# Decoder attention: another order of the step, whole V and O tiles, and plain float32 for 128-column blocks

## The chip, the cores and the metric

The kernel runs on one core of a Trainium2 chip. The metric is device time in microseconds (us) of one execution; a run is repeated, and the median counts.

## The reference, cut to what matters

A decoder layer on x of 16 x 256 x 512 in float32: causal self-attention with 16 heads of 128, a cross layer, a feed-forward layer, each with a residual and a layer norm. The change touches the first alone:

```python
q = jnp.einsum('bpd,hde->bphe', x, W_Q) + b_Q      # k and v alike
scores = jnp.einsum('bqhe,bkhe->bhqk', q, k) / ATTN_SCALE
scores = jnp.where(causal, scores, IGNORE)
attn = jax.nn.softmax(scores, axis=-1)
z = jnp.einsum('bkhe,bhqk->bqhe', v, attn)
out = jnp.einsum('bqhe,hed->bqd', z, W_O) + b_O
```

## The kernel before

**Split numbers.** Float32 operands are kept as two tiles of the type fp32r, a high part (ScalarE casts, the type keeps fewer bits) and a low part (VectorE subtracts the high part from the float32). `mm3` (L502 to L507) makes one product of three: high with high, high with low, low with high, into the same PSUM region. Nearly all of TensorE's work is such trios, at L505, L506 and L507.

**Tiling.** The attention runs over 4 groups of 4 heads; in a group over the 16 batches; in a batch over the 4 heads `h`. One (batch, head) is a step: 256 steps. The sequence of 256 is two tiles of 128 rows (`TPB`), and the 512 features are four chunks (`CH`).

- `queries_keys` projects one head's q or k: 4 chunks x 3 products of 256 columns, 24 for both.
- `scores` has two blocks for causality: queries 0 to 127 against 128 keys (128 columns), queries 128 to 255 against 256 keys (256 columns); 6 products.
- `transposes` turns the 384 columns of normalised probabilities, 3 products with the identity.
- `mix` is the product with V: 256 columns for the keys of tile 0, 128 columns for those of tile 1; 6 products.
- `values` makes V for a tile of 128 rows and all four heads of the group (12 products of 512 columns) and `outputs` adds z times W_O for one tile (12 products of 512 columns). Each is called in two halves (`HALVES`), and the transposes stand between the halves.

**Order.** Every engine's order is written out by hand in a function `attend(b)`. On TensorE a step is: scores of h; q and k of the next step; first half of an O tile (h = 0, 1, of the batch before) or of a V tile (h = 2, 3, of the next batch); transposes of h; the second half; `mix` of h. VectorE has, in a step: `row_max` (mask and row maximum, L1118), weight splits if any, q_lo, `normalise` (L1124 to L1127), k_lo, pt_lo (`pt_split`), adding an O tile or v_lo, z_lo. ScalarE: `exps`, q_hi, k_hi, pt_hi, weight splits, v_hi, z_hi. PSUM has one bank for each of q, k, V, O, scores, transposed probabilities and z, so a semaphore says each time that the readers are done.

**Weights.** Each group has 16 units of 128 x 512 in the order V (4), q and k of each head (8), O (4). They come through a ring of 4 buffers by DMA from SyncE's queue and are split by ScalarE (w_hi) and VectorE (w_lo, L1092), at steps that `SPLIT_LAST` and `SPLIT_FIRST` fix for the last batch of a group and the first of the next. GpSimd splits x, one batch ahead. Before the first step the kernel computes both V tiles of batch 0 and then q and k of head 0.

The program prints the functions that the diff touches:

## Time and profile before

| | |
|---|---|
| three runs | 2914.1, 2915.61, 2917.36 us; median 2915.61 |
| profiled execution, its span | 2912.4 us, 51448 instructions; no time outside the span is known for it |
| TensorE products | 2821.6 us, 97% |
| TensorE weight loads (PEld) | 2472.9 us, 85% |
| VectorE (DVE) | 1667.2 us, 57% |
| ScalarE (ACT) | 1154.5 us, 40% |
| GpSimd (POOL) | 404.5 us, 14% |
| attention | from 0 to about 1969 us |
| DMA | 106.21 MB, 36 GB/s over the span |

Product rows overlap: a product is in the pipeline for longer than the array needs for it. What TensorE spends on one is the distance from its start to the next start.

### The profile page before, as it was taken

How to read it: one execution, taken by the hardware profiler on the slowest of the kernel's cores; microseconds unless marked ns; L12 is line 12 of the kernel's file. 1: busy time of each engine (PE TensorE's matmuls, PEld its weight loads, DVE VectorE, ACT ScalarE, POOL GpSimd, SP SyncE). 2: the span in 40 equal slices, each digit the busy share in tenths (PEclk: the TensorE clock that was granted, in tenths of full speed). 3: DMA queues.
4: the chain of work that ended last, by engine and by line, in shares of the span. 5: the costliest groups of instructions: out<-in, count | busy, mean ns of one | idle time of the engine just before them, and what ended most of it. 6: DMA issues, size and time to landing. Idle time of an engine off the chain costs nothing.

```text
span 2912.4 us, 51448 instructions
## 1 busy us (share of the span) xinstructions
PE 2821.6 (97%) x17778; PEld 2472.9 (85%) x17778; DVE 1667.2 (57%) x4206; ACT 1154.5 (40%) x3038; POOL 404.5 (14%) x282
## 2 busy tenths in 40 slices
PE   7999999999999999999999999999899989999998
PEld 6888888888888888888888888878788877888886
DVE  5555555555555655555565565657677777444344
ACT  4444444444444544444454444435433322223231
POOL 2212111010010101101011010104422210000000
PEclk9999999999999999999999999999899999999999
DMA  3101111100001200000120000003200013000000
GB/s 128 49 33 49 33 33 62 42 27 18 20 25 33 70 18 21 24 18 27 33 71 19 18 27 18 20 26 101 87 29 29 14 36 84 29 15 14 14 14 29
DMA packets 45407, 106.21 MB, mean 36 GB/s; under 512 B 5169, under 2 KB 13617, under 8 KB 45105
## 3 DMA queue, kind: packets, MB, share of 16 engines
q1 hardware_dynamic: 45360, 105.62, 11.4%
q8 instruction: 26, 0.43, 0.1%
q14 instruction: 21, 0.16, 0.0%
HBM read 97.21 MB, written 8.39 MB: 36 GB/s over the span
## 4 chain that ended last, share of the span: by engine, by line
PE 67%; issue 21%; DVE 7%; ACT 4%; POOL 1%; DVEq 0%; DMA 0%; ACTq 0%; POOLq 0%
PE psum L505 21%; PE psum L507 20%; PE psum L506 20%; PE psum L554 3%; DVE probs L1127 2%; DVE q_lo L1096 1%; PE psum L615 1%; ACT q_hi L867 1%; DVE probs L1126 1%; ACT probs L882 1%; ACT z_hi L896 1%; DVE psum L1118 1%; DVE w_lo L1092 1%; PE psum L720 1%; ACT probs L880 0%
## 5 line engine op out<-in xcount | busy, mean ns | idle before, releaser
L507 PE MATMUL psum<-x_hi,w_lo 128*128 128x256 f32 x2048 | 580.1, 283 | 0.0
L505 PE MATMUL psum<-x_hi,w_hi 128*128 128x256 f32 x2048 | 579.6, 283 | 0.5 <-DVE w_lo L1092 0.5
L506 PE MATMUL psum<-x_lo,w_hi 128*128 128x256 f32 x2048 | 579.8, 283 | 0.0
L505 PEld LDWEIGHTS psum<-x_hi,w_hi 128*128 128x128 f32 x2048 | 392.6, 192 | 0.8 <-DVE w_lo L1092 0.7
L507 PEld LDWEIGHTS psum<-x_hi,w_lo 128*128 128x128 f32 x2048 | 392.8, 192 | 0.0
L506 PEld LDWEIGHTS psum<-x_lo,w_hi 128*128 128x128 f32 x2048 | 392.4, 192 | 0.0
L1096 DVE SCALAR_TENSOR_TENSOR q_lo<-psum,bias_all,q_hi 128x256 fp32r<-128x256 f32 x256 | 123.8, 484 | 307.8 <-ACT q_hi L867 307.8
L401 POOL CAST x_hi<-x_raw 128x1024 fp32r<-128x1024 f32 x63 | 67.8, 1076 | 1613.2 <-PE psum L507 1608.5
L806 PE MATMUL psum<-xt_hi,f_w 128*128 128x512 f32 x704 | 277.1, 394 | 7.9 <-DVE xt_lo L1231 6.2
L1133 DVE TENSOR_TENSOR pt_lo<-psum,pt_hi 128x384 fp32r<-128x384 f32 x256 | 142.7, 557 | 246.2 <-ACT pt_hi L889 246.2
L806 PE MATMUL psum<-xt_lo,f_w 128*128 128x512 f32 x704 | 275.6, 391 | 0.0
L889 ACT CAST pt_hi<-psum 128x384 fp32r<-128x384 f32 x256 | 122.7, 479 | 317.9 <-PE psum L554 317.9
L505 PE MATMUL psum<-w_hi,x_hi 128*128 128x512 f32 x512 | 214.0, 418 | 10.4 <-DVE w_lo L1092 8.6
L896 ACT ACTIVATE z_hi<-psum,bias_all 128x256 fp32r<-128x256 f32 x256 | 121.5, 475 | 239.9 <-PE psum L507 236.6
L505 PE MATMUL psum<-w_hi,z_hi 128*128 128x512 f32 x512 | 213.6, 417 | 1.9 <-DVE z_lo L1096 1.1
L880 ACT ACTIVATE probs<-psum,negmax 128x128 f32<-128x128 f32 x256 | 94.0, 367 | 280.6 <-DVE negmax L1118 280.6
L507 PE MATMUL psum<-w_hi,z_lo 128*128 128x512 f32 x512 | 202.8, 396 | 0.0
L507 PE MATMUL psum<-w_hi,x_lo 128*128 128x512 f32 x512 | 202.8, 396 | 0.0
L506 PE MATMUL psum<-w_lo,x_hi 128*128 128x512 f32 x512 | 202.7, 396 | 0.0
L506 PE MATMUL psum<-w_lo,z_hi 128*128 128x512 f32 x512 | 202.7, 396 | 0.0
L867 ACT ACTIVATE k_hi<-psum,bias_all 128x256 fp32r<-128x256 f32 x256 | 121.5, 475 | 147.8 <-PE psum L507 147.8
L1118 DVE CUSTOM_DVE_ANT_0 psum<-psum,mask 128x128 f32<-128x128 f32 (+1 forms) x512 | 172.0, 377 | 6.7 <-issue 6.0
(159 smaller groups left out, 6743.6 us busy)
## 6 DMA issues: line engine op xcount, KB each, us to landing
x_raw<-in_xT SPq DMA_DIRECT2D x64, 512.0 KB, 3.7
w_raw<-in_w_attn SPq DMA_DIRECT2D x64, 256.0 KB, 2.8
ctx_raw<-in_ctxT SPq DMA_DIRECT2D x32, 512.0 KB, 3.4
w_abs<-in_w_abs SPq DMA_DIRECT2D x64, 132.0 KB, 2.1
f_raw<-in_w_ffn SPq DMA_DIRECT2D x33, 256.0 KB, 3.0
acc<-in_x SPq DMA_DIRECT2D x16, 512.0 KB, 4.8
out<-y SPq DMA_DIRECT2D x32, 256.0 KB, 2.1
wgo_raw<-in_w_gate SPq DMA_DIRECT2D x1, 1024.0 KB, 4.9
```

The source lines that it names most:

```text
L505: pe.matmul(out_ap, lh, rh, start=first, stop=False, skip_group_check=True)
L506: pe.matmul(out_ap, lh, rl, start=False, stop=False, skip_group_check=True)
L507: return pe.matmul(out_ap, ll, rh, start=False, stop=last, skip_group_check=True)
L554: mm = pe.transpose(ps_pt[:, i * P:(i + 1) * P], probs[:, i * P:(i + 1) * P], ident[:, :])
L806: mm = pe.matmul(bank[f % 2 * 2 + m].rearrange("p (j n) -> p j n", j=2), w, x[:, :, c, :], start=(c == 0 and i == 0), stop=(c == CH - 1 an ...
L867: nc.scalar.activation((k_hi if part else q_hi)[:, :], (ps_k if part else ps_q)[:, 0:SEQ], ACT.Identity, bias=bias_of(b, part, h)).then_in ...
L880: nc.scalar.activation(probs[:, 0:P], ps_s[:, 0:P], ACT.Exp, bias=negmax[:, 0:1], scale=-1.0, accum_out=rowsum[:, 0:1])
L889: nc.scalar.copy(pt_hi[:, :], ps_pt[:, 0:KEYS]).then_inc(s_pthi, 1)
L896: nc.scalar.activation(z_hi[:, b.slot, h, :], ps_z[:, 0:SEQ], ACT.Identity, bias=bias_of(b, 2, h)).then_inc(s_zhi, 1)
L1096: nc.vector.scalar_tensor_tensor(out=out_ap, in0=ps, scalar=bias_ap, in1=hi_ap.bitcast(F32), op0=ALU.add, op1=ALU.subtract).then_inc(done, 1)
L1118: nc.vector.tensor_tensor_reduce(s, s, mask[:, SEQ - (qt + 1) * P:SEQ], -SCALE, 3e38, ALU.add, ALU.min, negmax[:, qt:qt + 1]).then_inc(s_m ...
L1133: nc.vector.tensor_tensor(out=pt_lo[:, :], in0=ps_pt[:, 0:KEYS], in1=pt_hi[:, :].bitcast(F32), op=ALU.subtract).then_inc(s_ptlo, 1)
```

## The change

1. **Order of the step.** `mix` of a step is issued in the step after it, between q and k of the one to come. The transposes stand last. `values` and `outputs` are whole tiles: V tile 1 of the batch at h = 0, O tiles of the batch before at h = 1 and 2, V tile 0 of the next batch at h = 3 (in the very last batch O tiles at h = 2 and 3).
2. **Plain float32 blocks.** The 128-column block of the scores is one product of float32 tiles q_all and k_all, and that of `mix` one of v_all and pt_all, in place of trios. ScalarE writes q_all, k_all and pt_all, VectorE v_all (whole V tile 1); high and low parts of q cover 128 columns instead of 256, those of pt 256 instead of 384, those of V one tile instead of two.
3. **Followers.** VectorE and ScalarE follow the new order: pt_lo and pt_hi first in a step, z after the queries of the next; weight splits at a step's end; the statistics of the last group at h = 3. Units are in the order q and k of head 0, V, the other q and k, O; the first scores come behind V tile 0 alone.

The diff, cut to its core:

```diff
-SPLIT_LAST = ((0, 1, 2), (3, 4, 5), (6, 7), (8, 9))
-SPLIT_FIRST = ((10, 11), (), (12, 13, 14, 15), ())
+UNIT_V, UNIT_O = 2, 12
+SPLIT_LAST = ((0, 1), (2, 3, 4, 5), (6, 7), (8, 9))
+SPLIT_FIRST = ((10, 11), (), (), (12, 13, 14, 15))
...
-                for qt in range(TPB):
-                    q = [x[:, qt * P:(qt + 1) * P] for x in (q_hi, q_lo)]
-                    k = [x[:, 0:(qt + 1) * P] for x in (k_hi, k_lo)]
-                    mm = mm3(ps_s[:, qt * P:qt * P + (qt + 1) * P], q, k, qt == 0, qt == TPB - 1)
-                mm.then_inc(s_scores, 1)
+                pe.matmul(ps_s[:, 0:P], q_all[:, :], k_all[:, :], start=True, stop=False, skip_group_check=True)
+                mm3(ps_s[:, P:KEYS], (q_hi[:, :], q_lo[:, :]), (k_hi[:, :], k_lo[:, :]), False, True
+                    ).then_inc(s_scores, 1)
...
-                for kt in range(TPB):
-                    v = [x[:, b.slot, kt, h * DH:(h + 1) * DH] for x in (v_hi, v_lo)]
-                    p = [x[:, 0:SEQ] if kt == 0 else x[:, SEQ:KEYS] for x in (pt_hi, pt_lo)]
-                    mm = mm3(ps_z[:, kt * P:SEQ], v, p, kt == 0, kt == TPB - 1)
-                mm.then_inc(s_z, 1)
+                mm3(ps_z[:, 0:SEQ], [x[:, b.slot, h * DH:(h + 1) * DH] for x in (v_hi, v_lo)],
+                    (pt_hi[:, :], pt_lo[:, :]), True, False)
+                pe.matmul(ps_z[:, P:SEQ], v_all[:, b.slot, h * DH:(h + 1) * DH], pt_all[:, :], start=False, stop=True,
+                          skip_group_check=True).then_inc(s_z, 1)
...
             def attend(b):
                 for h in range(GH):
                     scores(b, h)
-                    nb, nh = (b, h + 1) if h + 1 < GH else (b.next(), 0)
-                    if not (b.end and h + 1 == GH):
-                        queries_keys(nb, nh, 0)
-                        queries_keys(nb, nh, 1)
-                    for part in range(2):
-                        if h < TPB and not (b.start and b.first):
-                            outputs(b.prev(), h, part)
-                        if h >= TPB and not b.end:
-                            values(b.next(), h - TPB, part)
-                        if part == 0:
-                            transposes(b, h)
-                    mix(b, h)
+                    more = not (b.end and h + 1 == GH)
+                    if more:
+                        queries_keys(*step_after(b, h), 0)
+                    if not (b.start and b.first and h == 0):
+                        mix(*step_before(b, h))
+                    if more:
+                        queries_keys(*step_after(b, h), 1)
+                    if h == 0:
+                        values(b, 1)
+                    elif b.end:
+                        if h >= TPB:
+                            outputs(b.prev(), h - TPB)
+                    elif h <= TPB:
+                        if not (b.start and b.first):
+                            outputs(b.prev(), h - 1)
+                    else:
+                        values(b.next(), 0)
+                    transposes(b, h)
 
             over_groups(pe, attend)
+            mix(Batch(BATCH - 1, 0, GROUPS - 1), GH - 1)
             for tt in range(TPB):
-                for part in range(2):
-                    outputs(Batch(BATCH - 1, 0, GROUPS - 1), tt, part)
+                outputs(Batch(BATCH - 1, 0, GROUPS - 1), tt)
...
-                nc.scalar.activation((k_hi if part else q_hi)[:, :], (ps_k if part else ps_q)[:, 0:SEQ],
-                                     ACT.Identity, bias=bias_of(b, part, h)
+                ps, all_ap, hi_ap = (ps_k[:, 0:SEQ], k_all, k_hi) if part else (ps_q[:, P:SEQ], q_all, q_hi)
+                nc.scalar.activation(all_ap[:, :], (ps_k if part else ps_q)[:, 0:P], ACT.Identity,
+                                     bias=bias_of(b, part, h))
+                nc.scalar.activation(hi_ap[:, :], ps, ACT.Identity, bias=bias_of(b, part, h)
                                      ).then_inc(s_khi if part else s_qhi, 1)
...
+                nc.scalar.copy(pt_all[:, :], ps_pt[:, SEQ:KEYS])
+                nc.scalar.copy(pt_hi[:, :], ps_pt[:, 0:SEQ]).then_inc(s_pthi, 1)
...
+                    later_step = not (b.start and b.first and h == 0)
+                    more = not (b.end and h + 1 == GH)
+                    if later_step:
+                        pt_split(*step_before(b, h))
+                    if h == 0:
+                        v_split(b)
                     exps(b, h)
-                    if not (b.end and h + 1 == GH):
-                        nb, nh = (b, h + 1) if h + 1 < GH else (b.next(), 0)
-                        qk_hi(nb, nh, 0)
-                        qk_hi(nb, nh, 1)
-                    pt_split(b, h)
+                    if more:
+                        qk_hi(*step_after(b, h), 0)
+                    if later_step:
+                        z_split(*step_before(b, h))
+                    if more:
+                        qk_hi(*step_after(b, h), 1)
                     for u in SPLIT_FIRST[h] if b.first else ():
                         split_w(b.hg, u)
                     for u in SPLIT_LAST[h] if b.last and not b.end else ():
                         split_w(b.hg + 1, u)
-                    if h >= TPB and not b.end:
-                        v_split(b.next(), h - TPB)
-                    z_split(b, h)
                     if h == 1:
                         sum_abs(b)
...
+                if tt == 0:
+                    dve.wait_ge(s_vhi, after(b.all + 1))
+                    nc.vector.tensor_tensor(out=v_lo[:, b.slot, :], in0=ps_v[:, :], in1=v_hi[:, b.slot, :].bitcast(F32),
+                                            op=ALU.subtract).then_inc(s_vlo, 1)
+                else:
+                    dve.wait_ge(s_v, after(TPB * b.all + TPB))
+                    nc.vector.tensor_copy(v_all[:, b.slot, :], ps_v[:, :]).then_inc(s_vlo, 1)
...
+                    later_step = not (b.start and b.first and h == 0)
+                    more = not (b.end and h + 1 == GH)
+                    stats_too = isinstance(b.hg, int) and b.hg == GROUPS - 1 and not b.first and not b.end
+                    if later_step:
+                        pt_split(*step_before(b, h))
                     row_max(b, h)
-                    if isinstance(b.hg, int) and b.hg == GROUPS - 1 and not b.first:
-                        if 1 <= h <= TPB:
-                            row_stats_1(b.prev(), h - 1)
-                        elif h == GH - 1:
-                            keep_stats_1(b.prev())
-
-                    if b.first and not (h == 0 and b.start):
-                        for u in SPLIT_FIRST[h - 1] if h else SPLIT_LAST[GH - 1]:
-                            split_w(b.hg, u)
-                    if b.last and h and not b.end:
-                        for u in SPLIT_LAST[h - 1]:
-                            split_w(b.hg + 1, u)
-                    more = not (b.end and h + 1 == GH)
-                    nb, nh = (b, h + 1) if h + 1 < GH else (b.next(), 0)
-                    if more:
-                        qk_lo(nb, nh, 0)
+                    if h < TPB:
+                        v_split(b, h)
+                    elif b.end:
+                        if h == GH - 1:
+                            add_output(b.prev(), 0)
+                    elif not (b.start and b.first):
+                        add_output(b.prev(), h - TPB)
                     normalise(b, h)
                     if more:
-                        qk_lo(nb, nh, 1)
-                    pt_split(b, h)
-                    if h < TPB:
-                        if not (b.start and b.first):
-                            add_output(b.prev(), h)
-                    elif not b.end:
-                        v_split(b.next(), h - TPB)
-                    z_split(b, h)
+                        qk_lo(*step_after(b, h), 0)
+                    if stats_too and h == GH - 1:
+                        row_stats_1(b.prev(), 0)
+                    if later_step:
+                        z_split(*step_before(b, h))
+                    if more:
+                        qk_lo(*step_after(b, h), 1)
+                    if stats_too and h == GH - 1:
+                        row_stats_1(b.prev(), 1)
+                        keep_stats_1(b.prev())
+                    for u in SPLIT_FIRST[h] if b.first else ():
+                        split_w(b.hg, u)
+                    for u in SPLIT_LAST[h] if b.last and not b.end else ():
+                        split_w(b.hg + 1, u)
```

How the instructions stand. First TensorE, the end of a step and the start of the next in a batch with weights in place, before: `mix` and the scores follow each other.

```order
L505 MATMUL psum<-pt_hi,v_hi 128x256 [waits s_zlo,s_ptlo]
L506 MATMUL psum<-pt_lo,v_hi 128x256
L507 MATMUL psum<-pt_hi,v_lo 128x256
L505 MATMUL psum<-pt_hi,v_hi 128x128
L506 MATMUL psum<-pt_lo,v_hi 128x128
L507 MATMUL psum<-pt_hi,v_lo 128x128
L542 REGISTER_ALU
L505 MATMUL psum<-k_hi,q_hi 128x128 [waits s_klo]
L506 MATMUL psum<-k_lo,q_hi 128x128
L507 MATMUL psum<-k_hi,q_lo 128x128
L505 MATMUL psum<-k_hi,q_hi 128x256
L506 MATMUL psum<-k_lo,q_hi 128x256
```

After, on TensorE: the transposes and behind them the scores of the next step.

```order
L561 MATMUL psum<-ident,probs 128x128 [waits s_norm]
L561 MATMUL psum<-ident,probs 128x128 x2
L552 MATMUL psum<-k_all,q_all 128x128 [waits s_klo]
L516 MATMUL psum<-k_hi,q_hi 128x256
L517 MATMUL psum<-k_lo,q_hi 128x256
L518 MATMUL psum<-k_hi,q_lo 128x256
```

And `mix` of head 0, in the step of head 1, between the last product of the queries and the first of the keys:

```order
L518 MATMUL psum<-x_hi,w_lo 128x256
L516 MATMUL psum<-pt_hi,v_hi 128x256 [waits s_zlo,s_vlo,s_ptlo]
L517 MATMUL psum<-pt_lo,v_hi 128x256
L518 MATMUL psum<-pt_hi,v_lo 128x256
L572 MATMUL psum<-pt_all,v_all 128x128
L516 MATMUL psum<-x_hi,w_hi 128x256 [waits s_wlo]
```

Transposes and `mix` were in the same step with half a tile between them; now the scores and the queries lie between. VectorE in the step of head 0 or 1, before, from k_lo on (negmax rows belong to the row maximum):

```order
L1096 SCALAR_TENSOR_TENSOR k_lo<-psum,bias_all,k_hi 128x256
L1133 TENSOR_TENSOR pt_lo<-psum,pt_hi 128x384 [waits s_pthi]
L1143 ISA
L1144 ISA [waits s_o]
L1145 ISA [waits s_bo]
L1145 TENSOR_TENSOR acc<-psum,acc 128x512
L1096 ISA [waits s_zhi]
L1096 SCALAR_TENSOR_TENSOR z_lo<-psum,bias_all,z_hi 128x256
L1118 ISA psum,negmax<-psum,mask 128x128 [waits s_scores]
```

After, from k_lo of the step of head 0 through the step of head 1:

```order
L1111 SCALAR_TENSOR_TENSOR k_lo<-psum,bias_all,k_hi 128x256
L1152 TENSOR_TENSOR pt_lo<-psum,pt_hi 128x256 [waits s_pthi]
L1137 ISA psum,negmax<-psum,mask 128x128 [waits s_scores]
L1137 ISA negmax 128x1
L1137 ISA psum,negmax<-psum,mask 128x256
L1137 ISA negmax 128x1
L1127 ISA
L1128 COPY v_all<-psum 128x512 [waits s_v]
L1143 RECIPROCAL inv<-rowsum 128x2 [waits s_exp]
```

pt_lo went ahead of the row maximum, z_lo behind the normalising, and the copy v_all stands between the two, with `mix` of head 0 waiting for it (s_vlo above).

## Rows read from the trace of the kernel before

**Rows 1.** The page, section 1: busy us, share of the span, instructions.

```profile
PE 2821.6 (97%) x17778; PEld 2472.9 (85%) x17778; DVE 1667.2 (57%) x4206; ACT 1154.5 (40%) x3038; POOL 404.5 (14%) x282
```

**Rows 2.** Windows: length, busy us (instructions) per engine, granted clock, DMA share, GB/s.

```profile
0.00:57.20 57.20, 39.63 (x228) 34.16 (x229) 28.65 (x65) 24.81 (x61) 15.11 (x14) 0.94 0.50 163
57.20:1951.30 1894.10, 1881.24 (x12792) 1676.96 (x12791) 1070.26 (x3146) 824.55 (x2559) 252.70 (x151) 1.00 0.10 31
```

**Rows 3.** Timeline (start, length in us): first scores of batches 0, 1, 2, 15, 16, 18.

```profile
24.01 0.33 PE L505 MATMUL psum<-k_hi,q_hi 128*128 128x128 f32 x1 [1.14 <-DVE k_lo L1096]
57.21 0.28 PE L505 MATMUL psum<-k_hi,q_hi 128*128 128x128 f32 x1
87.42 0.28 PE L505 MATMUL psum<-k_hi,q_hi 128*128 128x128 f32 x1
...
479.20 0.27 PE L505 MATMUL psum<-k_hi,q_hi 128*128 128x128 f32 x1
509.40 0.28 PE L505 MATMUL psum<-k_hi,q_hi 128*128 128x128 f32 x1
571.57 0.28 PE L505 MATMUL psum<-k_hi,q_hi 128*128 128x128 f32 x1
```

**Rows 4.** Timeline of TensorE: scores of one step, then mix and the next scores.

```profile
1000.86 0.28 PE L505 MATMUL psum<-k_hi,q_hi 128*128 128x128 f32 x1
...
1007.59 0.31 PE L505 MATMUL psum<-pt_hi,v_hi 128*128 128x256 f32 x1
1007.74 0.28 PE L506 MATMUL psum<-pt_lo,v_hi 128*128 128x256 f32 x1
...
1007.98 0.22 PE L505 MATMUL psum<-pt_hi,v_hi 128*128 128x128 f32 x1
1008.03 0.28 PE L506 MATMUL psum<-pt_lo,v_hi 128*128 128x128 f32 x1
1008.15 0.27 PE L507 MATMUL psum<-pt_hi,v_lo 128*128 128x128 f32 x1
1008.26 0.28 PE L505 MATMUL psum<-k_hi,q_hi 128*128 128x128 f32 x1
...
1008.60 0.33 PE L505 MATMUL psum<-k_hi,q_hi 128*128 128x256 f32 x1
...
1009.00 0.28 PE L505 MATMUL psum<-x_hi,w_hi 128*128 128x256 f32 x1
```

**Rows 5.** Waits from 57.2 to 1951.3: total us, times, longest us.

```profile
PEld psum L554 <- DVE probs L1127: 44.5, 88, 1.7
```

**Rows 6.** Timeline of TensorE: plain float32 products, after the attention.

```profile
1969.08 1.06 PE L623 MATMUL psum<-wx_raw 128*128 128x128 f32 x8
```

**Rows 7.** Timeline of VectorE: a row maximum, and what starts right behind it.

```profile
1002.25 0.29 DVE L1118 CUSTOM_DVE_ANT_0 psum<-psum,mask 128x128 f32<-128x128 f32 x1
...
1002.84 1.29 DVE L1092 TENSOR_TENSOR w_lo<-w_raw,w_hi 128x512 fp32r<-128x512 f32 x2
```

**Rows 8.** Timeline: from the transposes to the low part that mix waits for.

```profile
1005.86 0.49 PE L554 MATMUL psum<-ident,probs 128*128 128x128 f32 x3
...
1006.39 0.48 ACT L889 CAST pt_hi<-psum 128x384 fp32r<-128x384 f32 x1 [1.10 <-PE psum L554]
...
1006.90 0.56 DVE L1133 TENSOR_TENSOR pt_lo<-psum,pt_hi 128x384 fp32r<-128x384 f32 x1 [0.93 <-ACT pt_hi L889]
```

**Rows 9.** Groups by form: busy us, mean ns, idle before and its releasers.

```profile
L1107 DVE TENSOR_TENSOR v_lo<-psum,v_hi 128x512 fp32r<-128x512 f32 x128 | 88.5, 691 | 128.3 <-ACT v_hi L874 128.3
...
L874 ACT CAST v_hi<-psum 128x512 fp32r<-128x512 f32 x128 | 75.1, 586 | 112.3 <-PE psum L507 112.3
...
L1358 DVE TENSOR_SCALAR f_neg<-f_raw,thr 128x512 f32<-128x512 f32 x33 | 15.8, 480 | 0.0
```

**Rows 10.** Timeline of the start.

```profile
8.58 0.77 PE L505 MATMUL psum<-w_hi,x_hi 128*128 128x512 f32 x1 [8.58 <-DVE w_lo L1092]
...
12.35 2.37 DVE L1092 TENSOR_TENSOR w_lo<-w_raw,w_hi 128x512 fp32r<-128x512 f32 x2 [2.11 <-ACT w_hi L860]
```

More of the change, by code:

```diff
@@ L523, in queries_keys, with values @@
                 project(ps_k if part else ps_q, part, h, b, s_k if part else s_q)
-            def values(b, tt, part):
+            def values(b, tt):
                 n = TPB * b.all + tt
-                if part == 0:
-                    pe.wait_ge(s_x, after(b.all + 1))
-                    pe.wait_ge(s_vlo, after(n))
-                for c in HALVES[part]:
+                pe.wait_ge(s_x, after(b.all + 1))
+                pe.wait_ge(s_vlo, after(n))
+                for c in range(CH):
                     if b.first:
@@ L535, in values @@
                     mm = mm3(ps_v[:, :], x, w, c == 0, c == CH - 1)
[L536 to L537 removed]
+                mm.then_inc(s_v, 1)
             def scores(b, h):
@@ L913, in _ @@
             act.wait_ge(s_primed, 2)
-            for tt in range(TPB):
-                v_split(Batch(0), tt)
             qk_hi(Batch(0), 0, 0)
@@ L1132, in pt_split @@
                 dve.wait_ge(s_pthi, after(n + 1))
-                nc.vector.tensor_tensor(out=pt_lo[:, :], in0=ps_pt[:, 0:KEYS], in1=pt_hi[:, :].bitcast(F32),
+                nc.vector.tensor_tensor(out=pt_lo[:, :], in0=ps_pt[:, 0:SEQ], in1=pt_hi[:, :].bitcast(F32),
                                         op=ALU.subtract).then_inc(s_ptlo, 1)
@@ L1184, in _ @@
             dve.wait_ge(s_primed, 2)
-            for tt in range(TPB):
-                v_split(Batch(0), tt)
             qk_lo(Batch(0), 0, 0)
```

69 lines of the change are left out of this document (36 added, 33 removed).

## The prediction

> **What bounds the kernel now.** I read the page first: TensorE is busy for 97% of the span [rows 1]. The windows then split the span: the attention steady state, from 57.2 to 1951.3 us, has TensorE busy for 1881 of 1894 us at a granted clock of 1.00 (2.4 GHz), while VectorE is busy for 57% and ScalarE for 44% [rows 2]. So only TensorE's own work, and the moments in which it waits, are worth anything. The time of a batch comes from the first score product of head 0: 13 batches take 391.78 us, 30.14 each; the first takes 33.20; the two around a change of head group take 62.17, which is 1.9 more than two ordinary ones [rows 3]. A step is one head of one batch. The step from 1000.86 to 1008.26 takes 7.40 us and its product with V waits at most hundredths: four such are 29.60, so an ordinary batch holds 0.54 us of waits [rows 4]. The waits view says which: weight loads for the transposes wait 44.5 us for the normalised rows [rows 5], and VectorE's low parts hold the product with V up.
>
> **The exchange of the 128-column blocks.** In a step, the product with V and the scores are twelve instructions from 1007.59 to 1009.00, 1.41 us [rows 4]. Six have 256 columns, six 128. The 128-column ones do not cost half: they start 0.11 apart, against 0.12 for 256 columns (the last three, from 1008.60, take 0.40 with the changeover) [rows 4]. Plain float32 is in the trace once: the four 128x128 products of L623 stand as eight loads and eight products, 1.06 us from the first start to the last end, each lasting 0.275; so starts are (1.06-0.275)/7 = 0.112 apart, and one plain product costs 0.22 [rows 6]. A three-part block costs 0.33. The new sequence is six at 0.12 and four at 0.112, 1.17, and I keep the 0.03 by which the first gap after a semaphore (0.15) exceeds 0.12 [rows 4]: 1.20, so 0.21 saved a step. Bounds: 0.17, if the changeover costs what it does now for each block apart, and 0.25.
> The Trainium skill, FP8 and Floating Point Precision, section TensorE Precision Notes, speaks against it: true FP32 makes four passes through the array, where FP32 with reduced precision is read in one. By passes, three against four, the exchange would lose; the rows have the loads setting the pace of small blocks, and the rival below prices the other reading.
>
> **The waits that go.** Transposes now stand last in a step, behind everything. Counting from S, the first score product: scores end at 0.58, queries at 2.02 (12 x 0.12), the V product of the step before at 2.62, keys at 4.06, the output or V tile (12 x 0.23) at 6.84. The normalised rows need: scores 0.8, row maximum 0.6 [rows 7], exponentials and scaling some 1.9, about 3.6 even behind another task. Slack 3 us: I take the whole 0.54 a batch away. The V product is fed by the transposes of the step before. Now its chain runs from the first transpose at 1005.86 over pt_hi at 1006.39 and pt_lo at 1006.90 to 1007.46 [rows 8]: 1.60 us. ScalarE has one more 128-column copy ahead (some 0.17 of pitch, by the slope between the 384- and 512-column casts of 0.48 and 0.59 [rows 8, 9]), and 256 instead of 384 columns to cast and subtract, which gives back 0.1 on each engine. So pt_lo is written at about S+1.2, the V product is due at S+2.02: slack 0.8. ScalarE's four activations for queries and keys, two of them new, lie in its 56% idle time: keys are out at S+4.06, k_lo by S+5.8, the next scores at 7.2. If that cover went, each new copy would cost its 0.3 in the chain.
>
> **The wait that comes.** The second V tile is no longer split ahead: its plain copy v_all is VectorE's, in the step of head 1, behind pt_lo and the row maximum, and the V product of head 0 waits for it in that same step. VectorE: pt_lo from S+0.76, its place free at 1.10, row maximum to 1.69 (0.59 from 1002.25 to 1002.84 [rows 7]), then 512 columns from PSUM. Bounds for the copy: 0.48, a one-input operation on SBUF [rows 9], and 0.69, a two-input one that reads PSUM [rows 9]; I take 0.69, since it too reads PSUM. Done at 2.38, and TensorE starts 0.13 after (pt_lo's end 1007.46 to 1007.59): 2.51 instead of 2.05. Wait 0.45 a batch; with 0.48 it is 0.24.
> The Trainium skill, VectorE: DVE Perf Modes, section Why PSUM operands drop a tier, puts float32 from PSUM at the single rate, the same end that I took; its two-rate case would give the other bound. What queues behind: nothing on TensorE is due, since z_hi, k_hi and the next transposes keep over 1 us.
> The first V tile is split in the step of head 0, written by about S+2.4, and the second V tile is due on TensorE at 4.06: free. The output tile is added in the step after it is computed, again by S+2.4, and the next one is due at 4.06: free. The statistics of the last group (two 0.69 us passes) move to the step of head 3, one between q_lo and k_lo, which has 1.4 us to its deadline, one behind k_lo: free.
>
> **Sum for an ordinary batch:** 4 x 0.21 + 0.54 - 0.45 = 0.93 us. For 62 batches: 57.7 us.
>
> **Changes of head group.** Weight splits stood between the row maximum and the normalising; now they stand at a step's end, where the latest consumer is pt_lo of the next. Four of them at 0.6 after k_lo (S+5.8) end at 8.2, near pt_lo's 7.9, and the V product is due at 9.2. I take the 1.9 us of each of the three changes away: 5.7 (bounds 0 and 5.7). The weights are read in another order, queries and keys of head 0 first, with the same DMAs in the same number on SP; GpSimd's instructions are unchanged.
>
> **The start.** Now both V tiles of batch 0 come first and the first scores are at 24.01 [rows 3]. TensorE begins at 8.58 [rows 10]. After: queries and keys from 8.58, 24 x 0.12 doubled while the clock is low, to 14.4; the sixth weight unit has its low part by 12.35+2.37 = 14.7 [rows 10]; V tile 0 until 17.2; scores at about 17.5. Then batch 0: a step with the second V tile 7.0, one without tile but with v_all's wait 6.3, one 5.8 (bound by k_lo), one with a V tile 7.2: batch 1 begins at 43.8, against 57.21. I count 12 us (bounds 4 and 14). **The end:** the outputs of batch 62 move into the last two steps; between 1951.3 [rows 2] and the next stage this fills a wait of TensorE: 1 us (0 to 2.5).
>
> **Sum:** 57.7 + 5.7 + 12 + 1 = 76.4. The span would be 2912.4 - 76.4 = 2836. The median of the runs is 2915.61, 3.2 above that span; I keep this distance: **2839 us**. The stage behind attention stays as it is.
> Its own range, from the bounds: block exchange 0.04 x 4 x 64 = 10 either way, the copy 13 less, groups and start up to 14 more, so 2816 to 2865.
>
> **Rivals.**
> The V product waits in every step: it stands only 2.02 us behind the scores, and its chain crosses TensorE, ScalarE and VectorE. If pt_lo comes 1.0 us later than I reckon (extra copies at 0.37 each, semaphores), 0.2 us a step remain: 256 x 0.2 = 51, which gives 2890. For it: that chain is 1.60 us long now and something was always between. Against: 0.8 of slack. Chance 0.12.
> Start and group changes give nothing, since DMAs or the low clock bound them: 2839 + 18 = 2857. Inside my range; chance 0.13.
> Passes, not loads, set the price of a 128-column block. A pass alone shows as 0.055 (1007.98 to 1008.03, its load already made [rows 4]); three are 0.17, a plain product 0.22. The exchange then costs 0.05 a block instead of gaining; 512 x 0.05 = 26 lost and 54 not gained: 2839 + 80 = 2919, no change. This is the reading by which the skill's four passes would decide. Against: the 0.11 spacing in rows 4. Chance 0.04.
> Slower: in the stream a plain product loads four times at 0.11, 0.44 instead of 0.22: 512 x (0.44 - 0.33) = 56 lost and 54 not gained, 2839 + 110 = 2949. It decides from 0.37 a block on, where the 76 us are used up. For it: L623 repeats one tile as both operands, a mild case. Against: eight loads for four products there. Chance 0.04.
> The forecast keeps 0.67.
>
> **How the numbers follow.** About 0.2% (6 us) is what a measurement of this kernel can tell from no change. The forecast, the start rival and the rival of the waits are all faster: 0.92, of which I leave 0.01 to an unseen wait; faster 0.91, same 0.04, slower 0.05. The range reaches from 2816, all favourable bounds together, to 2876, which takes in the start rival and half of the waits one.
>
> **What would show it.** After: a step of 7.15 to 7.2 us between first score products, a head-1 step 0.45 longer; L552 and L572 with 512 rows each at 0.112 apart; no wait for probs; a wait of TensorE for v_all in 64 places; first scores at 17.5, batch 1 at 44; an ordinary batch of 29.2. Wrong if steps of heads 0, 2 and 3 stay above 7.3, if pt_lo ends a wait in them, or if plain products start more than 0.15 apart.

## The result, and the profile after

The changed kernel takes 2836.47 us (median of 4 runs, 2835.13 to 2837.33), the kernel before 2916.42 us in the same comparison (2914.1 to 2917.36). The ratio is 0.9726, 95% interval 0.9712 to 0.974: 80 us or 2.7% less. 2839 us was forecast.

The page of the changed kernel, section 1, in the columns of [rows 1]:

```profile
PE 2737.5 (97%) x17266; PEld 2445.7 (86%) x17266; DVE 1545.4 (55%) x4206; ACT 1213.4 (43%) x3742; POOL 395.6 (14%) x282
```

TensorE has 512 instructions fewer, two a step, and is still busy for 97%. ScalarE has the new copies, VectorE shorter subtractions. The windows (columns as in [rows 2]), cut at the first scores of batch 1 and of the last step:

```profile
0.00:45.73 45.73, 33.12 (x204) 30.73 (x205) 26.98 (x62) 25.00 (x70) 15.46 (x14) 0.96 0.61 204
45.73:1872.90 1827.17, 1801.77 (x12289) 1651.44 (x12288) 942.73 (x3145) 882.58 (x3250) 246.41 (x151) 1.00 0.10 33
```

TensorE stands idle for 25 us in the long stretch. Its waits from 45 to 1890 us say for what (total us, times, longest):

```profile
PE psum L516 <- DVE v_all L1128: 21.3, 62, 0.3
PE psum L516 <- DVE pt_lo L1152: 1.6, 2, 1.1
PE psum L517 <- issue: 1.3, 2, 0.8
...
PE psum L552 <- issue: 1.1, 2, 0.6
```

The wait for the normalised rows [rows 5] is gone, and the wait for v_all has come, once a batch, as forecast. (The two waits for pt_lo are in the last steps, behind 1872.90.) This view counts a wait from the modelled end of the product before, so 0.34 here is more in the distance of the starts, as the rows below show. The timeline of TensorE, with the first scores of batches 0, 1, 2, 15, 16 and 18 (those of [rows 3]) and of the last batch:

```profile
16.94 0.38 PE L552 MATMUL psum<-k_all,q_all 128*128 128x128 f32 x2
...
45.73 0.39 PE L552 MATMUL psum<-k_all,q_all 128*128 128x128 f32 x2
...
74.80 0.39 PE L552 MATMUL psum<-k_all,q_all 128*128 128x128 f32 x2
...
452.66 0.39 PE L552 MATMUL psum<-k_all,q_all 128*128 128x128 f32 x2
...
482.08 0.39 PE L552 MATMUL psum<-k_all,q_all 128*128 128x128 f32 x2
...
542.16 0.39 PE L552 MATMUL psum<-k_all,q_all 128*128 128x128 f32 x2
...
1852.43 0.39 PE L552 MATMUL psum<-k_all,q_all 128*128 128x128 f32 x2
```

From batch 2 to batch 15 are 13 batches in 377.86 us, 29.07 each, against 30.14 before and 29.21 forecast. Two steps of one batch, of heads 0 and 1, show what they are made of:

```profile
1009.10 0.39 PE L552 MATMUL psum<-k_all,q_all 128*128 128x128 f32 x2
1009.24 0.36 PE L516 MATMUL psum<-k_hi,q_hi 128*128 128x256 f32 x1
...
1016.22 0.39 PE L552 MATMUL psum<-k_all,q_all 128*128 128x128 f32 x2
...
1018.11 0.28 PE L518 MATMUL psum<-x_hi,w_lo 128*128 128x256 f32 x1
1018.74 0.38 PE L516 MATMUL psum<-pt_hi,v_hi 128*128 128x256 f32 x1 [0.34 <-DVE v_all L1128]
...
1023.92 0.39 PE L552 MATMUL psum<-k_all,q_all 128*128 128x128 f32 x2
```

A step of head 0 is 7.12 us (1009.10 to 1016.22); before, a step with hardly a wait in it was 7.40 [rows 4]. Head 1's is 7.70: the last product of the queries starts at 1018.11, and the product with V 0.63 later, not 0.12. VectorE in the same stretch names the cause:

```profile
1016.99 0.42 DVE L1152 TENSOR_TENSOR pt_lo<-psum,pt_hi 128x256 fp32r<-128x256 f32 x1 [2.34 <-ACT pt_hi L900]
1017.33 0.29 DVE L1137 CUSTOM_DVE_ANT_0 psum<-psum,mask 128x128 f32<-128x128 f32 x1
...
1017.92 0.69 DVE L1128 COPY v_all<-psum 128x512 f32<-128x512 f32 x1
```

pt_lo is ready at 1017.41, 0.8 before TensorE wants it; v_all ends at 1018.61, and the product starts 0.13 later. And VectorE had been idle for 2.34 us before pt_lo. In the last 0.9 of them the V tile was complete (its last product starts at 1015.65 and is shown for 0.40), which is room enough for a copy of 0.69.

**Where the 77 us between the two profiled spans went** (2912.4 and 2835.2): start, up to the first scores of batch 1: 57.21 - 45.73 = 11.5. Batches 1 to 62: from 1872.4 (57.21 to 1929.60) to 1806.7, 65.7. Last batch and the outputs behind it, up to the first product of the next stage (1969.08 and 1890.02): 1.9. What follows took 1.8 more. Together 77.2, but for rounding.

### The profile page after: what moved, and what is told of

Its sections match the earlier page's. It is cut to its first block, busy times and chain, and to the rows that moved or that the text cites. A ratio compares the mean times of both kernels' runs of the same rounds, so it can differ in the third digit from the quotient of the medians.

```text
span 2835.2 us, 51056 instructions
## 1 busy us (share of the span) xinstructions
PE 2737.5 (97%) x17266; PEld 2445.7 (86%) x17266; DVE 1545.4 (55%) x4206; ACT 1213.4 (43%) x3742; POOL 395.6 (14%) x282
## 4 chain that ended last, share of the span: by engine, by line
PE 71%; issue 20%; DVE 6%; ACT 2%; POOL 1%; DMA 0%; DVEq 0%; POOLq 0%; ACTq 0%
PE psum L516 21%; PE psum L517 21%; PE psum L518 21%; PE psum L561 3%; PE psum L572 2%; PE psum L552 2%; DVE psum L1137 1%; DVE v_all L1128 1%; PE psum L623 1%; ACT pt_hi L900 1%; DVE y_raw L1403 1%; PE psum L728 1%; DVE y_raw L1397 0%; DVE negmax L1137 0%; DVE xn L1275 0%
## 5 line engine op out<-in xcount | busy, mean ns | idle before, releaser
L516 PE MATMUL psum<-x_hi,w_hi 128*128 128x256 f32 x2048 | 600.8, 293 | 8.5 <-DVE w_lo L1107 8.5
L517 PE MATMUL psum<-x_lo,w_hi 128*128 128x256 f32 x2048 | 580.1, 283 | 1.3 <-issue 1.3
L516 PEld LDWEIGHTS psum<-x_hi,w_hi 128*128 128x128 f32 x2048 | 392.3, 192 | 8.5 <-POOLq L403 8.5
L517 PEld LDWEIGHTS psum<-x_lo,w_hi 128*128 128x128 f32 x2048 | 392.6, 192 | 1.7 <-issue 1.7
L1152 DVE TENSOR_TENSOR pt_lo<-psum,pt_hi 128x256 fp32r<-128x256 f32 x256 | 108.7, 424 | 519.2 <-ACT pt_hi L900 519.2
L899 ACT COPY pt_all<-psum 128x128 f32<-128x128 f32 x256 | 68.4, 267 | 496.0 <-PE psum L561 495.9
L1111 DVE SCALAR_TENSOR_TENSOR k_lo<-psum,bias_all,k_hi 128x256 fp32r<-128x256 f32 x256 | 123.9, 484 | 236.2 <-ACT k_hi L878 236.2
L516 PE MATMUL psum<-w_hi,z_hi 128*128 128x512 f32 x512 | 201.9, 394 | 2.3 <-DVE z_lo L1111 1.1
L517 PE MATMUL psum<-w_lo,z_hi 128*128 128x512 f32 x512 | 201.3, 393 | 0.0
L516 PE MATMUL psum<-w_hi,x_hi 128*128 128x512 f32 x512 | 201.1, 393 | 0.0
L517 PE MATMUL psum<-w_lo,x_hi 128*128 128x512 f32 x512 | 201.0, 393 | 0.0
L876 ACT ACTIVATE k_all<-psum,bias_all 128x128 f32<-128x128 f32 x256 | 94.4, 369 | 185.8 <-PE psum L518 185.7
L1481 DVE TENSOR_TENSOR hid<-psum,sig 128x512 f32<-128x512 f32 x88 | 60.8, 691 | 200.6 <-ACT sig L1081 200.6
```

What stands on the lines that cost most here:

```text
L516: pe.matmul(out_ap, lh, rh, start=first, stop=False, skip_group_check=True)
L517: pe.matmul(out_ap, lh, rl, start=False, stop=False, skip_group_check=True)
L876: nc.scalar.activation(all_ap[:, :], (ps_k if part else ps_q)[:, 0:P], ACT.Identity, bias=bias_of(b, part, h))
L899: nc.scalar.copy(pt_all[:, :], ps_pt[:, SEQ:KEYS])
L1111: nc.vector.scalar_tensor_tensor(out=out_ap, in0=ps, scalar=bias_ap, in1=hi_ap.bitcast(F32), op0=ALU.add, op1=ALU.subtract).then_inc(done, 1)
L1152: nc.vector.tensor_tensor(out=pt_lo[:, :], in0=ps_pt[:, 0:SEQ], in1=pt_hi[:, :].bitcast(F32), op=ALU.subtract).then_inc(s_ptlo, 1)
```

## The experiments

The theory: the exchange of blocks brings most of it, about 0.21 us a step; the order takes one wait away and brings another of the same size, which is avoidable; start and changes of head group give the rest. The rivals: the order brings the gain; it is pt_lo, not v_all, that TensorE waits for; the remaining excess at a change of group comes from the weight splits. Every time below is a median, beside runs of the kernel before on the same chip (2915.15 us for experiments 1 to 4, 2915.55 for 5, 7, 8 and 10, 2915.82 for 6, 9 and 11). The changed kernel had 2916.42 beside it, so a difference to it has about a microsecond of uncertainty on top of the scatter of the runs.

**1. The blocks alone.** The order of the kernel before, with the changed kernel's 128-column blocks:

```diff
-                for qt in range(TPB):
-                    q = [x[:, qt * P:(qt + 1) * P] for x in (q_hi, q_lo)]
...
+                pe.matmul(ps_s[:, 0:P], q_all[:, :], k_all[:, :], start=True, stop=False, skip_group_check=True)
+                mm3(ps_s[:, P:KEYS], (q_hi[:, :], q_lo[:, :]), (k_hi[:, :], k_lo[:, :]), False, True
+                    ).then_inc(s_scores, 1)
```

> The kernel before in its own order (half tiles of V and O, the product with V in its own step), with nothing changed but the 128-column blocks: both in plain float32, v_all copied by VectorE in its old place. If the weight loads set the price of those blocks, as the prediction has it, each step loses 0.21 to 0.25 us as in the changed kernel (its step went from 7.40 to 7.12 us), the wait before the transposes stays (0.54 us a batch): 255 x 0.21 to 0.25 = 54 to 64 us less, 2853 to 2863 us. If four passes of the columns set it, the step is dearer: above 2920 us. If the step became shorter through the order and not through the exchange, no more than 10 us go: above 2905 us.

Measured: 2859.83 us, ratio 0.981 (0.9794 to 0.9826), 55 us less. First scores of heads 0, 1 and 2 of a batch and of the next batch:

```profile
909.01 0.28 PE L547 MATMUL psum<-k_all,q_all 128*128 128x128 f32 x1
916.29 0.28 PE L547 MATMUL psum<-k_all,q_all 128*128 128x128 f32 x1
923.45 0.28 PE L547 MATMUL psum<-k_all,q_all 128*128 128x128 f32 x1
...
938.16 0.28 PE L547 MATMUL psum<-k_all,q_all 128*128 128x128 f32 x1
```

A step with hardly a wait takes 7.16 (916.29 to 923.45) in place of 7.40: the exchange is worth 0.24 a step in the old order too. A batch takes 29.23 (the mean of the 13 from batch 2 to 15; the one shown has 29.15) in place of 30.14. That is 0.91, a little less than four times 0.24, so the waits stay and are 0.05 longer. Four times 0.24 for 62 batches would be 60 us; 55 show between the first scores of batches 1 and 63, since the waits take 3 back and the first two changes of head group take 0.6 each. Batch 1 begins 1.4 later than before (58.61 against 57.21).

**2. The order alone.** The changed kernel with trios back in both blocks, and both V tiles split into high and low parts (diff 1 reversed, and `v_split(b, h)` on ScalarE for heads 0 and 1).

> The changed kernel with trios of fp32r again in the 128-column blocks, so that only the order is left: whole V and O tiles, product with V a step later, Q and K first at the start. Expected from the measured rows: start and end 12 us less, changes of group 1 us less, a batch 0.54 us less for the wait before the transposes and 0.12 less for whole tiles, and 0.6 more for the wait on the second V tile (v_lo on VectorE behind pt_lo and the row max), so nearly nothing a batch: 12 to 20 us less, 2896 to 2904 us. The rival that the order brought most of the gain has it below 2875 us. With the run of the plain blocks alone the two differences should add to the 80 us of the whole change, within 6.

Measured: 2888.34 us (2885.96 to 2891.68), ratio 0.9907 (0.9891 to 0.9924), 27 us less, more than expected. The largest of its waits from 45 to 1850 us, and the first scores of heads 0 and 1 and of the next batch:

```profile
PE psum L512 <- DVE v_lo L1119: 18.2, 60, 0.3
```

```profile
918.24 0.31 PE L512 MATMUL psum<-k_hi,q_hi 128*128 128x128 f32 x1
925.58 0.31 PE L512 MATMUL psum<-k_hi,q_hi 128*128 128x128 f32 x1
...
948.14 0.31 PE L512 MATMUL psum<-k_hi,q_hi 128*128 128x128 f32 x1
```

A batch takes 29.90, 0.24 less than before: the waits cancel, and each step is 0.06 shorter (7.34 against 7.40), where I had put 0.03 for whole tiles. The twelve products of a whole tile take 2.75 here (930.47 to 933.22); cut in two by the transposes they took 2.87 (1004.47 to 1005.86 and 1006.11 to 1007.59). Some of that 0.12 is lost again in the blocks around. A batch's 0.24 would make 15 us; 12.7 show between batches 1 and 63, since the changes of head group are dearer here. The start gives 8.5 (batch 1 at 48.75). The profiled execution was this kernel's slowest and is only 23 us shorter than the one before, so the other 4 us of the 27 are in no trace. The two halves add to 82 us, the whole change is 80: they add up nearly, and the exchange is two thirds of the gain.

**3. The V copy first on VectorE.**

```diff
+                    if h == 1:
+                        v_split(b, 1)
                     if later_step:
                         pt_split(*step_before(b, h))
                     row_max(b, h)
-                    if h < TPB:
-                        v_split(b, h)
+                    if h == 0:
+                        v_split(b, 0)
...
```

> The changed kernel with the copy of the second V tile first in VectorE's step of head 1, ahead of pt_lo and the row max, where the engine stands idle for about 2 us and the tile is complete. If the wait of TensorE for v_all is what makes the step of head 1 longer (7.71 against 7.12 us), that step falls to 7.12: 63 x 0.59 = 37 us less than the changed kernel, 2798 to 2803 us, and no wait for VectorE before the product with V is left. If it is pt_lo that is late and the copy only ends last by chance, the wait stays at 0.2 us or more and 25 us or less go: 2811 or more. If the copy delays the row max so that the transposes wait, nothing or less is gained.

Measured: 2797.68 us, ratio 0.9597 (0.9581 to 0.9613); 38.8 us less than the changed kernel. First scores of two batches in a row:

```profile
871.63 0.28 PE L552 MATMUL psum<-k_all,q_all 128*128 128x128 f32 x1
...
878.74 0.28 PE L552 MATMUL psum<-k_all,q_all 128*128 128x128 f32 x1
885.86 0.28 PE L552 MATMUL psum<-k_all,q_all 128*128 128x128 f32 x1
...
900.08 0.28 PE L552 MATMUL psum<-k_all,q_all 128*128 128x128 f32 x1
```

All steps are 7.11 to 7.12, a batch 28.45. No wait on v_all is left in its trace: the copy's place was the wait, and pt_lo was not late. Batches 1 to 62 give 37.6 of the 39 us, the start 2.0 (batch 1 at 43.73).

**4. The V copy on ScalarE**, behind pt_hi of the step of head 1:

```diff
+                    if h == 1:
+                        act.wait_ge(s_v, after(TPB * b.all + TPB))
+                        nc.scalar.copy(v_all[:, b.slot, :], ps_v[:, :]).then_inc(s_vlo, 1)
...
-                    dve.wait_ge(s_v, after(TPB * b.all + TPB))
-                    nc.vector.tensor_copy(v_all[:, b.slot, :], ps_v[:, :]).then_inc(s_vlo, 1)
...
```

> The changed kernel with the copy of the second V tile on ScalarE, behind pt_hi of the step of head 1, VectorE free of it. ScalarE is idle there for 1.1 us ahead of the exponentials, and a cast of such a tile takes it 0.60 us, so the copy should end before TensorE comes to the product: 2798 to 2803 us, as with the copy moved forward on VectorE. If ScalarE is late with it or with the exponentials behind it, the step of head 1 stays above 7.12 us: 2805 to 2836 us.

Measured: 2794.87 us (2793.07 to 2796.01), ratio 0.959 (0.9574 to 0.9606). The batches are as long as in experiment 3 (28.48); the start is a microsecond shorter (batch 1 at 42.73 against 43.73), which is within the scatter of the start seen below.

**5. The plain product doubled.** The first line of `scores` is issued twice.

> The changed kernel with the plain float32 product of the scores' 128-column block issued twice (it starts the block anew, so the result is the same): 256 products more, two weight loads and two matmuls each. If such a product costs the stream what its rows show, 2 x 0.112 us, this adds 256 x 0.224 = 57 us: 2890 to 2898 us, and a step of 7.34 us. If four passes of 128 columns set it, as the Trainium skill has it (FP8 and Floating Point Precision, section TensorE Precision Notes), a product would take 0.213 us by its columns (4 x 128 at 2.4 GHz), nearly the same, so this run does not tell the two apart by itself; it tells whether the product's price stands in the stream in full, and not behind loads or waits: with half of it hidden the time is 2865 us.

Measured: 2882.52 us, ratio 0.989 (0.9875 to 0.9905), 46 us more than the changed kernel, where 57 were expected. First scores of heads 0, 1 and 2 of batch 15:

```profile
461.03 0.28 PE L552 MATMUL psum<-k_all,q_all 128*128 128x128 f32 x1
468.37 0.28 PE L552 MATMUL psum<-k_all,q_all 128*128 128x128 f32 x1
476.08 0.28 PE L552 MATMUL psum<-k_all,q_all 128*128 128x128 f32 x1
```

Head 0's step is 7.34, 0.22 longer, the full price of a plain product. Head 1's is 7.71, as long as ever: there the product disappears in the wait for v_all. The copy stands behind the row maximum, which reads the scores, but the row maximum stands behind pt_lo, and that chain starts at the transposes: pt_lo starts at 469.14, 0.77 behind the step's first product, as in the changed kernel. 192 steps of 0.225 are 43 us. A wait on a fixed chain absorbs work put in front of it. Some 3.5 us more lie at the first two changes of head group (3.0 and 4.6 in excess of three ordinary batches, where the changed kernel has 2.3 and 1.8); at the second, TensorE stood for 1.99 us, and its granted clock was 0.52 from 1004.3 to 1007.3. The start, a microsecond shorter than the changed kernel's, takes part of that back.

**6. Loads or passes.** On the kernel of experiment 4, the 256-column block of the scores is plain float32 as well. The unsplit copies of Q and K are 256 columns wide for it. The splits of Q and K are still made, and no product uses them:

```diff
-                pe.matmul(ps_s[:, 0:P], q_all[:, :], k_all[:, :], start=True, stop=False, skip_group_check=True)
-                mm3(ps_s[:, P:KEYS], (q_hi[:, :], q_lo[:, :]), (k_hi[:, :], k_lo[:, :]), False, True
-                    ).then_inc(s_scores, 1)
+                pe.matmul(ps_s[:, 0:P], q_all[:, 0:P], k_all[:, 0:P], start=True, stop=False, skip_group_check=True)
+                pe.matmul(ps_s[:, P:KEYS], q_all[:, P:SEQ], k_all[:, :], start=False, stop=True,
+                          skip_group_check=True).then_inc(s_scores, 1)
...
```

> The kernel with the V copy on ScalarE (2794.9 us), with the scores' second block, 128 rows by 256 columns, as one plain float32 product too, in place of its trio of fp32r (the splits of Q and K are still made, and not used there; the unsplit copies are 256 wide). It tells what sets the price of a plain product. The trio takes 0.12 us an instruction, 0.36. If a plain product is two load-and-multiply pairs whatever its columns, it takes 2 x 0.12 = 0.24 us, each step loses 0.12 us, and 30 us go: 2765 us. If the columns pass four times, as the Trainium skill has it (FP8 and Floating Point Precision, section TensorE Precision Notes), it takes 4 x 256 columns at 2.4 GHz = 0.43 us, each step gains 0.07 us: 2813 us.

Measured: 2811.49 us, ratio 0.964 (0.9626 to 0.9655), 16.6 us more than experiment 4, where 18 was expected by passes and 30 less by loads. Timeline of TensorE over both plain blocks and the next trio's start:

```profile
605.94 0.39 PE L552 MATMUL psum<-k_all,q_all 128*128 128x128 f32 x2
606.16 0.60 PE L553 MATMUL psum<-k_all,q_all 128*128 128x256 f32 x2
606.41 0.47 PE L516 MATMUL psum<-x_hi,w_hi 128*128 128x256 f32 x1
606.72 0.28 PE L517 MATMUL psum<-x_lo,w_hi 128*128 128x256 f32 x1
```

From the first start of the 256-column block (606.16) to the L517 behind it are 0.56; less 0.12 for the fp32r product L516 between them, the block has 0.44, twice the 0.22 of the 128-column block (605.94 to 606.16). The steps agree: 7.19 to 7.20 in place of 7.12, 0.07 to 0.08 more for a block that took 0.36. The price doubles with the columns, so the passes set it, not the two loads. Four passes of 256 columns at 2.4 GHz are 0.427, an estimate by the rule of the Trainium skill (FP8 and Floating Point Precision, section TensorE Precision Notes), and the trace agrees. The next product's record starts 0.03 after the second plain one and is itself followed late: the changeover only seems free.

**7. The groups written out**, so that no engine jumps back between groups:

```diff
-    with eng.Fori(0, GROUPS - 1) as hg:
+    for hg in range(GROUPS - 1):
```

> The changed kernel with the loop over the four groups of heads written out, so that no engine jumps back between the first batch of a group and the loop over its batches; the loops over batches stay. The steps after the first batches of groups 2 and 3 have 1.9 and 1.5 us in excess and that of group 4, which no jump follows, none, though the weights are split alike in all. If the jump costs this, 3.4 us go: 2833 us, and the steps there read 7.12. If the splits of weights cost it, nothing goes: 2836 us. If the longer program costs loads of its own, it comes to above 2838 us.

Measured: 2831.36 us (2828.59 to 2832.09), ratio 0.971 (0.9697 to 0.9723); 5 us less than the changed kernel. First scores of batches 16 and 18, and of batch 17 between them, here:

```profile
480.47 0.39 PE L552 MATMUL psum<-k_all,q_all 128*128 128x128 f32 x2
...
509.48 0.27 PE L552 MATMUL psum<-k_all,q_all 128*128 128x128 f32 x1
...
538.55 0.27 PE L552 MATMUL psum<-k_all,q_all 128*128 128x128 f32 x1
```

and the first scores of batch 17 in the changed kernel:

```profile
511.97 0.37 PE L552 MATMUL psum<-k_all,q_all 128*128 128x128 f32 x1 [0.65 <-issue]
```

The two batches take 58.08 us, twice an ordinary one; in the changed kernel they take 60.08, with a wait on nothing but "issue". The second change gains 1.5, the third, which no jump follows, nothing. So the jump cost it. The other 1.6 us come from the start (batch 1 at 44.17 against 45.73), where the edit changes no order; they are within its scatter.

**8. Weight splits 10 and 11 a step later:** `SPLIT_FIRST` becomes `((), (10, 11), (), (12, 13, 14, 15))`.

> The changed kernel with the splits of weights 10 and 11 (Q and K of head 3) at the end of the step of head 1 in place of the end of head 0's. In the first batch they stand ahead of pt_lo on VectorE and took 3.29 us beside GpSimd's work, and TensorE stood 2.2 us before the product with V. If that is what made the start's second step 9.33 us, it falls to 6.3 to 7.3 us and the time by 2 to 3 us, to 2834 us; the later changes of group hardly move. If the step was long through loading of instructions (the trace names only issue there), it stays at 9.3.

Measured: 2839.91 us (2838.72 to 2841.99), ratio 0.9739 (0.9726 to 0.9752): 3.4 us slower than the changed kernel, where 2 to 3 faster was expected. The second step of the first batch did fall, from 9.33 to 6.03 us; the third rose to 12.67. Queues and engines around it, SyncE, then ScalarE:

```profile
15.73 16.06 SPq L287 DMA_DIRECT2D w_raw<-in_w_attn  x6
31.84 0.91 SPq L293 DMA_DIRECT2D w_abs<-in_w_abs  x2
```

```profile
35.63 0.28 ACT L915 ACTIVATE w_abs<-w_abs 128x88 f32<-128x88 f32 x1 [5.00 <-DMA w_abs<-in_w_abs]
...
36.57 0.37 ACT L900 CAST pt_hi<-psum 128x256 fp32r<-128x256 f32 x1
```

The weight buffers are a ring of four. SyncE cannot issue loads 14 and 15 before splits 10 and 11 are done, and the load of w_abs stands behind them in its queue; ScalarE waited 5.00 us for it, with pt_hi behind, and TensorE 4.9 us for pt_lo. After the wait TensorE's granted clock was 0.50 (38.0 to 41.0), which makes the rest of the step longer too. I had moved the split past VectorE's work and not asked what its buffer releases.

**9. The same with the sums over w_abs at head 3** in place of head 1.

> The kernel with the splits of weights 10 and 11 a step later, which came to 2839.9 us because ScalarE stood 5 us before the sums over w_abs in the first batch, whose load stands behind two loads of weights in SyncE's queue, and these behind the later splits. Here these sums stand two steps later, at the end of head 3's step. If that is the cause, the third step of the first batch falls from 12.67 to about 5.7 us and the time to 2832 to 2836 us. If TensorE was held by the splits themselves, it stays at 2840 us.

Measured: 2833.6 us (2832.03 to 2837.38), ratio 0.972 (0.9706 to 0.9733). The third step is 5.82 us, so w_abs's load was the cause. The time is 2.9 us below the changed kernel's, what experiment 8 was to bring; but batch 1 begins at 44.17, as in experiment 7 without this edit, so the gain cannot be told from the scatter of the start.

**10. Three edits together:** experiments 4, 7 and 8.

> Three edits together on the changed kernel: the copy of the second V tile on ScalarE (2794.9 us when alone), the splits of weights 10 and 11 a step later, and the groups written out. In the run of the copy on ScalarE the second step of the start was 6.28 us already, so the later splits give nothing more there; the unrolled groups give 3 us if jumps cost it: 2792 us. With no gain from them 2795 us.

Measured: 2796.5 us (2793.99 to 2797.34), ratio 0.9591 (0.9578 to 0.9604). Not 2792: experiment 8's third step came along, 12.47 us long.

**11. Experiments 4 and 7 together.**

> The changed kernel with the copy of the second V tile on ScalarE and the groups written out, the splits of weights where the changed kernel has them. The copy alone came to 2794.9 us with its jumps' 3.5 us still there; without them 2791 us (2789 to 2794). If the two gains overlap, or if the longer program costs elsewhere, 2795 us or more.

Measured: **2790.97 us** (2788.83 to 2792.11), ratio 0.9573 (0.956 to 0.9586), 45.5 us less than the changed kernel and the fastest of all. The gains add, as expected.

## Why the prediction was right, and where its steps were off

**What bounds.** Right: TensorE only. Every gain and loss traced was a change of its work, of its waits or, behind the longest waits, of its granted clock.

**The exchange.** The term was 0.21 a step; experiment 1 has 0.24, within the bounds of 0.17 to 0.25. The 0.112 taken for plain products from [rows 6] was right (0.22 for two, experiment 6), and so was 0.11 to 0.12 for each small product of a trio. I kept 0.03 for a changeover that is not there. The reason was half right: fp32r products of 128 columns are paced by something other than their columns, since halving the columns from 256 saves next to nothing [rows 4]. That this is the load was argued in the prediction, not tested alone. But the plain product's price grows like its passes (experiment 6); at 128 columns these come out like two loads at 0.11. That the reading by loads gave the right 0.22 is luck: it would have given 0.24 for 256 columns, where 0.44 was measured. So the rival of the passes had the right rule for the plain product and the wrong one for the trio, which it let go by 0.055 a pass. The four-load rival (0.44 for 128 columns) is excluded by the 0.22 more in experiment 5.

**Waits that go.** Right: no wait for probs is left, 0.54 us a batch. The rival that the product with V waits in every step had no share in it: steps of heads 0, 2 and 3 run at 7.12, and pt_lo has the 0.8 us of slack that was worked out.

**The wait that comes.** The place, the cause and the copy's length (0.69) were as forecast. 0.45 was too small; 0.59 was measured. The gap to the product is 0.51 more than a plain sequence (0.63 against 0.12), where the sum had 0.46, and the first product behind a wait is again followed late (0.21 at 1018.74, where 0.12 is usual), which the sum left out.

**A step besides.** Whole tiles and fewer changeovers give 0.06 a step (experiment 2) that the sum did not have. The changed kernel's step without a wait is 0.28 shorter (7.12 against 7.40). In all 4 x 0.28 + 0.54 - 0.59 = 1.07 a batch, against 0.93.

**Changes of head group.** Wrong: I took all 5.7 us away. The excess over three ordinary batches (452.66 to 542.16 less 87.21) is 2.3 at the first change, 1.8 at the second, 0.35 at the third: 4.5 remain. The splits did leave the path, as the third change shows. But 3.5 us stand at the jump of the loop over groups (experiment 7). In the kernel before, the step behind the jump is only some 0.3 longer than usual; why the same jump costs more now is not settled. The order alone is not the reason: with the old order and the new blocks (experiment 1) that step is 8.38 and 8.45 where 7.28 is usual, 1.1 more. Batches 1 to 62 with their changes gained 65.7, where 57.7 + 5.7 = 63.4 were forecast: one term too small, one too large. That the total came within 3 us of 2839 owes something to these two misses of opposite sign: the changes gave 0.9 (5.4 in excess before, 4.5 after) and not 5.7.

**The start.** 12 counted, though the prediction's own steps lead to 43.8, which is 13.4 less than 57.21; 11.5 measured. First scores at 16.94 (17.5), batch 1 at 45.73 (43.8). The miss is one step, the second, of 9.33 us where 6.3 was forecast:

```profile
26.11 0.41 DVE L1152 TENSOR_TENSOR pt_lo<-psum,pt_hi 128x256 fp32r<-128x256 f32 x1
27.03 0.68 DVE L1128 COPY v_all<-psum 128x512 f32<-128x512 f32 x1
27.81 0.36 PE L516 MATMUL psum<-pt_hi,v_hi 128*128 128x256 f32 x1 [2.17 <-issue]
```

Splits 10 and 11, two subtractions that took 3.29 us beside GpSimd's work, kept VectorE; pt_lo, the row maximum and the copy v_all stood behind them. TensorE waited 2.2 us and started 0.10 behind v_all's end (27.71), 1.3 behind pt_lo's. The sum had no term for the splits here. Nor had it one for what came next: from 28.5 to 31.0 the granted clock was 0.50, the lower of its two levels (1.2 GHz), and products of 256 columns started 0.21 apart instead of 0.12, about 1 us more (an estimate, 11 products at 0.09). Experiment 8 took this wait away, and hit another. The prediction's doubled pace for the first queries and keys was right (24 products from 8.50 to 13.76, 0.21 apart), but its words "while the clock is low" are not shown: the profile has a granted clock of 1.00 from 8.5 to 12.0.

**The end.** 1 forecast, 1.9 measured, lost again in the later stage (1.8 more), which was to stay as it is. Nothing was run on it.

## What to carry to other kernels

Price a product per kind from its spacing in the stream, and vary the columns before you say why: a split product of few columns and a plain one can cost the same for different reasons, and only the second grows with the columns. In a schedule by hand, an operation's place in its engine's queue is worth as much as its length: one copy moved ahead of two short tasks, into idle time, gave 39 us (2 of them at the start, which scatters by as much). Before you delay a step that frees a buffer, read what the loading queue has behind the load that waits for it.

## What the runs showed of the hardware

- A plain float32 product, 128 rows, costs 0.22 us with 128 columns and 0.44 with 256, at a granted clock of 1.00. The fp32r trio takes 0.36 for 256 columns. Plain wins at 128 columns (0.12 a block) and loses at 256 (0.08).
- A jump back of the loop over groups cost TensorE 2.0 and 1.5 us at its two passes in the changed kernel, shown only as "issue". Without the jump they went. What it costs differs between the kernels: up to 1.99 us of standing at once in experiment 5.
- Behind a stand of about 2 us or more TensorE's granted clock was 0.50 to 0.52 for a while, with 0.21 between products of 256 columns instead of 0.12: changed kernel 28.5 to 31.0, experiment 8 38.0 to 41.0, experiment 5 1004.3 to 1007.3. Such a wait costs more than its own length.
- Two subtractions on VectorE took longer beside GpSimd's. Splits 10 and 11 in the changed kernel, with GpSimd at work, and in the kernel of experiment 8, where it was idle:

```profile
22.90 3.29 DVE L1107 TENSOR_TENSOR w_lo<-w_raw,w_hi 128x512 fp32r<-128x512 f32 x2 [1.01 <-ACT w_hi L868]
...
23.89 3.42 POOL L423 TENSOR_TENSOR acc<-acc,bo_rows 128x512 f32 x2
```

```profile
30.14 1.29 DVE L1107 TENSOR_TENSOR w_lo<-w_raw,w_hi 128x512 fp32r<-128x512 f32 x2
```

The same two subtractions take 3.29 and 1.29 us. What the two engines share, no run here shows.
- The start scatters with how these splits meet GpSimd's work. In three kernels with v_all on VectorE behind pt_lo they took 1.70, 2.74 and 3.29 us (experiments 7 and 5, changed kernel), and the second step 6.84, 7.71 and 9.33. In three with the copy on ScalarE they took 1.71, 2.49 and 3.27 (experiments 6, 4 and 11), and the step 5.88, 6.28 and 7.50. Batch 1 began between 42.73 and 45.73 in these six and in experiment 3. A microsecond or two there says nothing about an edit elsewhere.
